# Row maxima of causal attention scores: products over 48 rows per head, filled into two banks at once

### Which function is being tuned?

```python
scores = jnp.einsum('bhqd,bhkd->bhqk', q, k) / math.sqrt(D)
causal = jnp.tril(jnp.ones((S, S), dtype=bool))
scores = jnp.where(causal, scores, -jnp.inf)
attn = jax.nn.softmax(scores, axis=-1)
op = jnp.einsum('bhqk,bhkd->bhqd', attn, v)
```

### What was edited?

The two heads of a pair get a product each over their own 48 rows (0 to 47, 64 to 111), one into each of two banks; an even step fills both banks and an odd step has nothing left on TensorE. From the second pair of a batch on, the fill of both banks waits for both earlier reductions (`sm_max >= n`, where it was `n - 1` for one bank). The mask is added per bank in two halves of 64 key columns, by products over 64 rows with a new constant `later_b`, which GpSimd builds in four more selects. VectorE's reductions are as many and as large, with the maxima written at other places. The lists of steps are as before.

```diff
@@ -603,9 +610,10 @@
                 bk = (ps_s if n < PAIRS // 2 else ps_st)[n % 2]
                 dve.wait_ge(s["sm_ps"], n + 1)
                 if f < PAIRS // 2:
-                    maxes = negm[:, 0, 4 * f:4 * f + 4]
+                    maxes = negm[:, 0, 8 * (f // 2) + f % 2:8 * (f // 2) + 8:2]
                 else:
-                    maxes = negm[:, 1, 2 * (f - PAIRS // 2):2 * (f - PAIRS // 2) + 2]
+                    h = 4 * ((f - PAIRS // 2) // 2) + f % 2
+                    maxes = negm[:, 1, h:h + 3:2]
                 dve.tensor_reduce(maxes, bk[:].rearrange("p (r k) -> p r k", r=maxes.shape[-1]), AX.X, ALU.max,
                                   negate=True).then_inc(s["sm_max"], 1)
@@ -805,25 +813,27 @@
             def row_maxima_scores(b, f):
 
                 n = FILLS * b + f
-                if n % FILLS >= 2:
-                    pe.wait_ge(s["sm_max"], n - 1)
-                bk = (ps_s if n < PAIRS // 2 else ps_st)[n % 2]
-                bank4 = bk[:].rearrange("p (r k) -> p r k", r=4)
-                bank2 = bk[:].rearrange("p (r k) -> p r k", r=2)
-                if f < PAIRS // 2:
-                    for i in range(4):
-                        j = 2 * f + i // 2
-                        pe.matmul(bank4[:, i], q_t[0:SHIFT, b % 2, j, i % 2, 0:P], k_t[0:SHIFT, b % 2, j, 0:P],
-                                  start=(i == 0), stop=False, skip_group_check=True)
-                    pe.matmul(bank4, ident_b[:], causal_b[:, None, :].broadcast_to([P, 4, P]), start=False, stop=True,
-                              skip_group_check=True).then_inc(s["sm_ps"], 1)
-                else:
-                    j = f - PAIRS // 2
-                    for r in range(2):
-                        pe.matmul(bank2[:, r], q_t[0:SHIFT, b % 2, j, r, P:S], k_t[0:SHIFT, b % 2, j, :],
-                                  start=(r == 0), stop=False, skip_group_check=True)
-                    pe.matmul(bank2[:, :, P:S], ident_b[:], causal_b[:, None, :].broadcast_to([P, 2, P]), start=False,
-                              stop=True, skip_group_check=True).then_inc(s["sm_ps"], 1)
+                banks = ps_s if n < PAIRS // 2 else ps_st
+                if f % 2 == 0:
+                    if f:
+                        pe.wait_ge(s["sm_max"], n)
+                    first, rows = f < PAIRS // 2, (slice(0, KROWS), slice(SLOT, SLOT + KROWS))
+                    pairs = range(2 * f, 2 * f + 4) if first else range(f - PAIRS // 2, f - PAIRS // 2 + 2)
+                    q0, k1 = (0, P) if first else (P, S)
+                    for i, j in enumerate(pairs):
+                        for r in range(2):
+                            pe.matmul(banks[r][:, i * k1:(i + 1) * k1], q_t[rows[r], b % 2, j, r, q0:q0 + P],
+                                      k_t[rows[r], b % 2, j, 0:k1], start=(i == 0), stop=False, skip_group_check=True)
+                    views = [bk[:].rearrange("p (r k) -> p r k", r=4 if first else 2) for bk in banks]
+                    for half in range(2):
+                        for r in range(2):
+                            side = slice(SLOT * r, SLOT * (r + 1))
+                            c0 = k1 - P + SLOT * half
+                            ins = pe.matmul(views[r][:, :, c0:c0 + SLOT], later_b[side, half, :],
+                                            ident_b[side, None, side].broadcast_to([SLOT, 4 if first else 2, SLOT]),
+                                            start=False, stop=True, skip_group_check=True)
+                            if half:
+                                ins.then_inc(s["sm_ps"], 1)
 
             def scores(b, g, i):
```

The constant on GpSimd, with a memset of `later_b` ahead of it:

```diff
@@ -377,8 +379,13 @@
                     if b == 0:
                         eng.affine_select(out=ident_b[:], in_=ident_b[:], compare_op=ALU.not_equal, fill=1.0, base=0,
                                           pattern=[[-1, P]], channel_multiplier=1)
-                        eng.affine_select(out=earlier[:], in_=earlier[:], compare_op=ALU.is_gt, fill=0.0, base=0,
-                                          pattern=[[1, E], [-1, E]], channel_multiplier=0)
+                        link(eng.affine_select(out=earlier[:], in_=earlier[:], compare_op=ALU.is_gt, fill=0.0, base=0,
+                                               pattern=[[1, E], [-1, E]], channel_multiplier=0))
+                        for r in range(2):
+                            for half in range(2):
+                                side = later_b[SLOT * r:SLOT * (r + 1), half, :]
+                                link(eng.affine_select(out=side, in_=side, compare_op=ALU.is_ge, fill=NEG,
+                                                       base=-SLOT * half, pattern=[[1, P]], channel_multiplier=-1))
                         eng.affine_select(out=causal_b[:], in_=causal_b[:], compare_op=ALU.is_ge, fill=NEG, base=0,
                                           pattern=[[-1, P]], channel_multiplier=1).then_inc(s["const"], 1)
                 elif part == "qk":
```

More of the change, by code:

```diff
@@ L141, in decoder_layer @@
         causal_b = sb("causal_b", [P, P], BF16)
+        later_b = sb("later_b", [P, 2, P], BF16)
         earlier = sb("earlier", [P, E, E])
@@ L359, in _ @@
             eng.memset(causal_b[:], 0.0)
+            eng.memset(later_b[:], 0.0)
             eng.memset(earlier[:], 1.0)
```

### What does the profiler show before the change?

The page is one execution under the profiler, slowest core; times in us unless marked ns, Lnnn a source line. Parts: engine busy times, 40 slices in busy tenths (PEclk is TensorE's granted clock), DMA queues, the critical chain, the costliest instruction groups (busy, mean ns, idle before and its releaser), DMA issues.

```text
span 269.6 us, 4787 instructions
## 1 busy us (share of the span) xinstructions
PE 256.9 (95%) x1770; PEld 204.6 (76%) x1770; DVE 163.0 (60%) x337; ACT 171.5 (64%) x288; POOL 121.3 (45%) x131
## 2 busy tenths in 40 slices
PE   7888989989999999999999999989999999999994
PEld 2457756857877778767788888878888887989884
DVE  3379985965768666775482665654644663654653
ACT  8369588988995999999998383177333452232220
POOL 4274573996869739698569156433030000000000
PEclk9999999999999999999999999999999999999999
DMA  7892000000002006100207700000000009800002
GB/s 212 332 409 84 1 2 0 4 6 0 2 0 78 5 0 227 50 5 0 80 2 214 216 0 4 0 0 4 0 0 0 2 29 249 233 0 0 2 1 78
DMA packets 11575, 17.07 MB, mean 63 GB/s; under 512 B 1617, under 2 KB 7953, under 8 KB 11553
## 3 DMA queue, kind: packets, MB, share of 16 engines
q1 hardware_dynamic: 11552, 16.77, 19.3%
HBM read 15.62 MB, written 1.08 MB: 62 GB/s over the span
## 4 chain that ended last, share of the span: by engine, by line
PE 74%; ACT 8%; issue 6%; DVE 5%; DMA 4%; POOL 2%; DVEq 0%; ACTq 0%; POOLq 0%
PE bank L783 25%; PE bank L894 12%; PE bank L796 11%; PE bank L837 4%; PE bank L947 4%; PE bank L790 3%; PE bank L904 3%; PE bank L861 3%; PE bank L823 2%; PE bank L816 2%; PE bank L841 2%; DMA q_t<-negm_t 2%; DMA comb_b<-comb_dram 2%; ACT prob L525 1%; ACT q_t L511 1%
## 5 line engine op out<-in xcount | busy, mean ns | idle before, releaser
L409 POOL TENSOR_TENSOR prob_lo<-prob,prob_hi 128x1536 f16<-128x1536 f32 x16 | 50.3, 3150 | 8.6 <-ACT prob_hi L532 8.6
L783 PE MATMUL bank<-x_hi,w_hi 128*128 128x512 f32 x112 | 45.6, 407 | 0.5 <-DVE h_c L751 0.4
L783 PE MATMUL bank<-x_hi,w_lo 128*128 128x512 f32 x112 | 44.2, 395 | 0.0
L783 PE MATMUL bank<-x_lo,w_hi 128*128 128x512 f32 x112 | 44.1, 393 | 0.0
L765 DVE TENSOR_TENSOR h_lo<-h_c,h_hi 128x512 fp32r<-128x512 f32 x28 | 20.3, 732 | 27.2 <-ACT h_hi L575 27.1
L609 DVE TENSOR_REDUCE negm<-bank 128x2 f32<-128x512 f32 (+1 forms) x48 | 31.5, 685 | 5.0 <-PE bank L818 3.0
L894 PE MATMUL bank<-w_hi,h_hi 128*128 128x256 f32 x112 | 32.7, 292 | 0.4 <-DVE h_lo L765 0.4
L569 ACT ACTIVATE h_s<-bank 128x512 f32<-128x512 f32 x28 | 16.5, 595 | 25.0 <-PE bank L783 24.9
L894 PE MATMUL bank<-w_lo,h_hi 128*128 128x256 f32 x112 | 31.7, 283 | 0.0
L894 PE MATMUL bank<-w_hi,h_lo 128*128 128x256 f32 x112 | 31.7, 283 | 0.0
L575 ACT CAST h_hi<-h_c 128x512 fp32r<-128x512 f32 x28 | 17.2, 618 | 22.4 <-PE bank L894 14.0
(11 more groups left out here) (123 smaller groups left out, 540.3 us busy)
## 6 DMA issues: line engine op xcount, KB each, us to landing
w_raw<-w SPq DMA_DIRECT2D x3, 1792.0 KB, 8.9
comb_b<-comb_dram SPq DMA_DIRECT2D x8, 256.0 KB, 5.2
res<-x SPq DMA_DIRECT2D x4, 256.0 KB, 7.4
ctxt_s<-ctx_t SPq DMA_DIRECT2D x4, 256.0 KB, 5.5
ctx_s<-ctx SPq DMA_DIRECT2D x4, 256.0 KB, 5.6
out<-res SPq DMA_DIRECT2D x8, 128.0 KB, 3.1
comb_b<-comb_dram SPq DMA_DIRECT2D x4, 224.0 KB, 4.6
wqkv_s<-wqkv SPq DMA_DIRECT2D x1, 768.0 KB, 5.4
```

Source lines behind the costliest of these rows:

```text
L409: eng.tensor_tensor(prob_lo[:, b % 2], prob[:, b % 2], prob_hi[:, b % 2], ALU.subtract)\
L783: ins = pe.matmul(dst, a(k), c(k), start=(k == 0 and i == 0), stop=(k == kt - 1 and i == 2))
```

### How long did it take before?

| what | value |
|---|---|
| time, median of 3 runs | 271.42 us (271.0 to 271.74) |
| span of the profiled execution | 269.6 us |
| PE busy | 256.9 us (95%) |
| DVE busy | 163.0 us (60%) |
| ACT busy | 171.5 us (64%) |
| POOL busy | 121.3 us (45%) |
| chain that ended last | PE 74%, ACT 8%, issue 6%, DVE 5%, DMA 4%, POOL 2% |

### Faster or slower?

New time over old: 1.065, so slower.

The changed kernel takes 288.38 us (median of 4 executions, 286.97 to 289.74) against 271.21 us for the kernel before on the same chip: ratio 1.065, 95% interval 1.061 to 1.069. That is 17.2 us slower; the forecast was 273.5 us with a range up to 278.0 us.

The account below looks back on a forecast made before the run. It took TensorE as nearly always busy from 22 to 118 us, with VectorE's reductions pacing tight runs of fills. Sum: 271.4 us - 5 us TensorE time saved + 7 us added wait, about 273.5 us, range 268.0 to 278.0.

Parts of the forecast that it names:

- what bounds the stretch: From 22 to 118 us, in tight runs of fills, VectorE's 48 reductions of 685 ns set the pace; the change leaves them.
- the added wait: Filling both banks behind both reductions adds 0.64 us of unhidden fill in about 14 of 24 pairs: 9 us, 7 counted.
- the term of 5 us for TensorE time saved: Fills cost TensorE about 22 us; side-by-side 48-row products save at most 11 us, perhaps half on the path: 5 us.

### Why was the prediction wrong?

**The main cause.** The changed kernel lost 17.2 us (288.38 against 271.21 us). The largest part, 10.0 us, is the wait for both banks: the kernel before with nothing but its fills paired behind one wait took 281.52 us against 271.52 us, at full clock, and the changed kernel with its banks filled in turn again came back by 8.3 us, to 280.04 us, some of it by a higher clock (0.968 to 0.988 instead of 0.953 to 0.970). In the changed kernel a pair of reductions of 1.29 us is followed by 0.72 us in which VectorE waits for the next pair of fills, 2.00 us per pair where reductions had run without a gap. The other 7 us came with the products of 48 rows and the masks of 64 rows, and most of them as half clock: TensorE ran at 1.2 instead of 2.4 GHz for some 27 us of the profiled execution. With three idle products put into the wait ahead of each pair the clock stayed up and the kernel took 284.08 us, although those products made a pair 0.17 us longer; without them it would take 281 to 284 us at full clock. The four executions of the changed kernel lie between 286.97 us at a mean clock of 0.970 and 289.74 us at 0.953; extended to 1.000 that gives about 282 us. By both estimates the clock cost some 4 to 7 us.

**Right: what bounds the stretch.** The prediction held that VectorE's reductions set the pace in the tight runs of fills. The reductions kept their 685 ns, and VectorE's idle time before them rose from 5.0 to 15.5 us.

**Right in mechanism, too small in size: the added wait.** It was forecast as 1.37 us of reductions plus 0.64 us of a fill that nothing hides, 2.01 us per pair; measured were 2.00 us. It was to arise in 14 pairs, 9 us in all; with the fills paired and nothing else changed, TensorE waited for reductions ahead of 13 pairs, 8.5 us. Of the 9 us, 7 us were counted as reaching the end; that kernel lost 10.0 us. So the whole of the wait reached the end, and the share taken off it was wrong.

**Wrong: the term of 5 us for TensorE time saved.** The prediction took up to 11 us as saved and half of that as on the path. The products of 48 rows do pass two at a time, four in 0.34 us. But a change between products of 64 rows or fewer and products of full height (112 or 128 rows) costs 0.28 us in and out: with the masks alone narrow, and the banks filled in turn, a fill of the first queries went from 0.63 to 0.91 us and the kernel took 279.50 us against 270.03 us, at a clock of 0.992 or higher in every execution. With the products alone narrow it took 279.67 us, 279.34 to 279.76 us in its three executions at full clock. In the changed kernel a pair changes height once each way, and a passage with two fills of the second queries took 1.08 us instead of 1.31 us: 0.23 us saved. Over 24 pairs that would be some 5 us of TensorE's time, an estimate, and little or none of it shows at the end: the changed kernel at full clock, by the estimates above 281 to 284 us, is no faster than the pairing alone with 281.52 us.

**Missing: the clock.** The sum had no term for it, since the clock row of the kernel before showed full speed throughout; it cost some 4 to 7 us. With the wait at its measured 10.0 us and the saving as forecast, the sum would have given 276.4 us, inside the range. Without the saving it gives 281.4 us, and with the clock 285 to 288 us. So the saving that did not arrive and the clock that was not counted put the time 10 us above the range.

**Open: what brought the clock down.** The kernels with products of 112 and masks of 128 rows kept a mean clock of 0.998 or more in every execution whose clock is on record, with the fills paired too. All falls are in kernels with narrow products or masks: in every execution of the changed kernel (0.953 to 0.970) and of the same with its banks filled in turn (0.968 to 0.988), in one of four with the products alone narrow (0.970) and, for some 4 us, in one of four with the masks alone narrow (0.992). With both narrow and in turn, TensorE was busy 5.89 of the 6.00 us at the end of which the clock fell, so idle time is not needed for a fall. In the changed kernel the first fall did follow idle time, with TensorE busy 2.15 of 4.00 us. With idle products of full height in the wait the clock stayed at 0.998 or more, although products and masks were narrow. So narrow products or masks go with the falls, and full-height work in the wait kept the clock up; why, and why in some executions only, no run shows.

### What carries over to other kernels?

Before two banks are filled together, ask what the reader of those banks does meanwhile: if it is the slower side, two banks behind one wait are one buffer, and the whole fill is added to every round. Products of low height have to save more than their two ends cost: between products of full height each excursion cost 0.28 us here, and a passage of two fills kept only 0.23 us of its gain. And narrow products can come with a lower clock for all the work around them, so the clock row is the first thing to read after such a change.

### What did the runs show of the hardware?

Not expected: a change between products of full height and products of 64 rows or fewer cost TensorE 0.28 us in and out. With the masks alone narrow a fill went from 0.63 to 0.91 us, with the products alone narrow from 0.37 to 0.64 us; in the first the weight load after the mask shows 0.21 us of idle time that no instruction explains. Not expected either: the granted clock was 0.50 for 12 us in which TensorE showed no idle time, after 6 us with 5.89 us busy, with products of 48 and masks of 64 rows filled in turn, and for 16 us without idle time in one execution with only the products narrow; while with the fills paired and products of full height, gaps such as 0.57 us before a fill left it at full speed.
